# The last token tile on VectorE, and the first chunk of a mixture ahead of maxima and gate

**Trace summary.** One profiled execution on the slowest core, in us unless ns is written; L12 is line 12 of the kernel. 1 busy time (PEld: TensorE's weight loads), 2 busy tenths in 40 slices (PEclk: granted clock), 3 DMA queues, 4 the chain that ended last, 5 costly groups with the idle time before them and its releaser, 6 DMA issues.

```text
span 1505.2 us, 28257 instructions
## 1 busy us (share of the span) xinstructions
PE 1399.6 (93%) x9616; PEld 1023.9 (68%) x9616; DVE 1026.9 (68%) x1894; ACT 790.6 (53%) x1444; POOL 590.6 (39%) x807
## 2 busy tenths in 40 slices
PE   7876899999999999999999999999999999999977
PEld 6644677676676767677676767677676767677655
DVE  3466576767777686767767686767767676777642
ACT  3346364655637464654637465564737465563621
POOL 1111353534344352534344353534435343434333
PEclk9978899999999999999999999999999999999989
DMA  5521112121202112121102112121101112120100
GB/s 158 150 71 59 47 43 64 49 69 49 60 17 68 41 56 62 49 69 49 54 23 70 41 56 62 49 69 44 50 24 68 50 49 69 49 62 21 36 29 28
DMA packets 98364, 84.09 MB, mean 56 GB/s; under 512 B 49440, under 2 KB 62752, under 8 KB 98336
## 3 DMA queue, kind: packets, MB, share of 16 engines
q1 hardware_dynamic: 98336, 83.72, 18.6%
HBM read 58.79 MB, written 20.71 MB: 53 GB/s over the span
## 4 chain that ended last, share of the span: by engine, by line
PE 81%; ACT 6%; DVE 6%; issue 3%; SPq 1%; DMA 1%; POOL 1%; ACTq 0%; POOLq 0%; DVEq 0%
PE g_bank L1013 44%; PE g_bank L1188 10%; PE o_bank L1142 6%; PE s_bank L1116 4%; PE d_bank L1148 4%; PE s_bank L1092 3%; ACT s_bank L613 2%; PE s_bank L1126 2%; ACT pq L612 2%; PE s_bank L1013 2%; ACT buf L501 2%; PE o_bank L1019 2%; PE d_bank L1019 2%; PE s_bank L1019 1%; DVE mm L829 1%
## 5 line engine op out<-in xcount | busy, mean ns | idle before, releaser
L829 DVE TENSOR_REDUCE mm<-s_bank 128x3 f32<-128x462 f32 (+1 forms) x384 | 200.2, 578 | 187.1 <-PE s_bank L1092 187.1
L833 DVE TENSOR_TENSOR pq<-s_bank,pq 128x512 f16<-128x512 f32 x320 | 220.2, 688 | 69.6 <-ACT s_bank L613 68.9
L612 ACT ACTIVATE pq<-s_bank 128x512 f16<-128x512 f32 x320 | 192.3, 601 | 97.6 <-PE s_bank L1120 97.6
L1188 PE MATMUL g_bank<-buf,WkT 128*128 128x512 f32 x768 | 201.7, 413 | 38.4 <-DVE buf L738 38.4
L1013 PE MATMUL g_bank<-xnT,WqT 128*128 128x512 f32 x768 | 202.1, 410 | 3.6 <-DVE xnT L817 2.1
L1188 PEld LDWEIGHTS g_bank<-buf,WkT 128*128 128x128 f32 x768 | 143.0, 194 | 84.0 <-DVE buf L738 40.1
L1013 PE MATMUL g_bank<-WvT,buf 128*128 128x512 f32 x768 | 196.8, 400 | 2.2 <-POOL buf L433 2.2
L613 ACT ACTIVATE s_bank<-s_bank 128x512 f32<-128x512 f32 x320 | 194.7, 609 | 0.0
L1013 PE MATMUL g_bank<-WoT,buf 128*128 128x512 f32 x768 | 193.0, 401 | 0.0
L1013 PE MATMUL g_bank<-WrT,buf 128*128 128x512 f32 x768 | 189.7, 396 | 2.3 <-DVE place L855 2.3
L437 POOL TENSOR_TENSOR buf<-place,buf 128x512 fp32r<-128x512 f32 x64 | 82.7, 1292 | 245.8 <-ACT buf L501 245.8
(11 more groups left out here) (121 smaller groups left out, 2138.9 us busy)
## 6 DMA issues: line engine op xcount, KB each, us to landing
xa<-in_x SPq DMA_DIRECT2D x64, 256.0 KB, 3.6
x<-in_x SPq DMA_DIRECT2D x64, 256.0 KB, 2.8
out<-x SPq DMA_DIRECT2D x48, 256.0 KB, 2.0
k_all<-k_scratch SPq DMA_DIRECT2D x16, 256.0 KB, 2.8
k_low<-k_scratch SPq DMA_DIRECT2D x16, 256.0 KB, 2.9
v_main<-v_scratch SPq DMA_DIRECT2D x16, 256.0 KB, 2.8
place<-x SPq DMA_DIRECT2D x16, 256.0 KB, 2.3
out<-place SPq DMA_DIRECT2D x16, 256.0 KB, 2.0
```

What stands on the lines that cost most here:

```text
L612: nc.scalar.activation(pq[:, n, HI, :], bank[:, :], ACT.Exp, scale=SCALE).then_inc(p_hi, 1)
L829: nc.vector.reduce_max(maxima, scores, AX.X).then_inc(reduced, 1)
L833: nc.vector.tensor_tensor(pq[:, n, LO, :], score_bank[5 * g + n][:, :], pq[:, n, HI, :], ALU.subtract).then_inc(p_lo, 1)
L1188: ins = nc.tensor.matmul(K_BANK[c][:, :], WkT2[:, s, e, cols(c)], buf3[:, m, e, :], start=(e, n) == (0, 0), stop=(e, n) == (C - 1, len(PRO ...
```

**Old kernel.**

- median of 3 runs: 1506.6 us (1502.66 to 1508.21)
- profiled execution: 1507.09 us, span 1505.2 us, mean granted clock 0.977
- TensorE (PE) busy: 1399.6 us, 93%
- VectorE (DVE) busy: 1026.9 us, 68%
- ScalarE (ACT) busy: 790.6 us, 53%
- GpSimd (POOL) busy: 590.6 us, 39%
- chain that ended last: PE 81%, ACT 6%, DVE 6%
- longest wait of PE: 38.4 us, 16 times, before `ffn_k`'s matmuls (L1188) for VectorE's low halves (L738)

**Task.**

```python
# x: (4, 2048, 512), ctx: (4, 154, 512), 16 heads of 32
x = x + tanh(g_xattn) * cross_attention(layernorm(x), ctx)      # Wq, Wk, Wv, Wo
h = layernorm(x)
h_prev = concatenate([zeros, h[:, :-1]], axis=1)                # the token before
xr = mu_r * h + (1 - mu_r) * h_prev
xk = mu_k * h + (1 - mu_k) * h_prev
ffn = sigmoid(xr @ W_r) * (square(relu(xk @ W_k)) @ W_v)
out = x + tanh(g_ffn) * ffn
```

**Change tried.** VectorE normalizes the last token tile itself, with the mean and `rstd` in one `tensor_scalar`, and takes that tile's difference; ScalarE and GpSimd keep the other three. On TensorE the transposition of the last tile stands ahead of `ffn_v(i - 1, 3)` and the maxima of round 4 behind it. On VectorE `gated` of the last tile moves behind the first `xk_low`, and all four reductions of round 4 move behind the mixture. On ScalarE both halves of query 3 follow the last copy into `x2`. Block i's `p_low(i, 0, 4)` stands ahead of `k_relu(i - 1, 3)`, and `ffn_r` waits for its operand chunk by chunk. The first gate's count starts at 1 through an extra memset, so waits on `u_ready` grow by one.

```diff
@@ -153,6 +153,7 @@
         x2_done, x2_ready = sem("x2_done"), sem("x2_ready")
         x2_first, carry_ready = sem("x2_first"), sem("carry_ready")
         diff_ready = sem("diff_ready")
+        xn2_last, diff_last = sem("xn2_last"), sem("diff_last")
         xk_mixed, xk_hi = sem("xk_mixed"), sem("xk_hi")
         xr_mixed, xr_hi = sem("xr_mixed"), sem("xr_hi")
         xk_lo, xr_lo = sem("xk_lo"), sem("xr_lo")
@@ -285,7 +286,7 @@
             def keep_x1(i):
 
                 later(sp, out_stored[TT - 1], 16 * i)
-                sp.wait_ge(xn2_ready, (i + 1) * TT)
+                sp.wait_ge(xn2_last, i + 1)
                 sp.dma_start(kept, x1[:, TT - 1, :]).then_inc(x1_kept, 16)
 
             for u in range(8):
@@ -398,11 +399,15 @@
             nc.gpsimd.memset(v_tail[:, :, :, :, :], 0.0).then_inc(consts_ready, 1)
 
             def norm(which, i, t):
+
                 n = i * TT + t + 1
+                last = which == 1 and t == TT - 1
                 pool.wait_ge(mean_ready[which], 2 * n)
                 nc.gpsimd.tensor_tensor(ve[:, which, t:t + 1], mv[:, which, t, 1:2], eps[:, :], ALU.add).then_inc(var_eps_ready[which], 1)
                 pool.wait_ge(var_eps_ready[which], n)
                 nc.gpsimd.tensor_tensor(rstd[:, which, t:t + 1], ve[:, which, t:t + 1], minus_half[:, :], ALU.pow).then_inc(rstd_ready[which], 1)
+                if last:
+                    return
                 pool.wait_ge(rstd_ready[which], n)
                 nc.gpsimd.tensor_tensor(nb[:, which, t:t + 1], nm[:, which, t:t + 1], rstd[:, which, t:t + 1], ALU.mult).then_inc(norm_ready[which], 1)
 
@@ -440,7 +445,7 @@
 
                 if t == TT - 1:
                     pool.wait_ge(x1_kept, 16 * (i + 1))
-                pool.wait_ge(u_ready, i * TT + t + 1)
+                pool.wait_ge(u_ready, i * TT + t + 2)
                 rows = x1[:, t, :] if t < TT - 1 else kept
                 nc.gpsimd.tensor_tensor(rows, th[t % 2], rows, ALU.add).then_inc(out_ready, 1)
 
@@ -478,7 +483,7 @@
                 difference(i, 0)
                 norm(1, i, 2)
                 norm(1, i, 3)
-                for t in range(1, TT):
+                for t in range(1, TT - 1):
                     difference(i, t)
 
                 pool.wait_ge(xk_mixed, (i + 1) * C)
@@ -568,7 +573,7 @@
                     act.wait_ge(x2_done, i * TT + t - 1)
                 elif pre:
                     act.wait_ge(xT_done, (i + 1) * TT + t + 1)
-                act.wait_ge(norm_ready[1], i * TT + t + 1)
+                act.wait_ge(norm_ready[1], i * (TT - 1) + t + 1)
                 nc.scalar.activation(xn2[t % 2], x1[:, t, :], ACT.Identity, bias=nb[:, 1, t:t + 1],
                                      scale=rstd[:, 1, t:t + 1]).then_inc(xn2_ready, 1)
 
@@ -710,12 +715,11 @@
                     for g in range(G - 1):
                         q_split(i + 1, g, True)
                 for t in range(TT):
-                    norm2(i, t, pre)
-                    if pre and t == TT - 1:
-                        q_high(i + 1, 3, True)
+                    if t < TT - 1:
+                        norm2(i, t, pre)
                     x2_copy(i, t)
                 if pre:
-                    q_copy(i + 1, 3, True)
+                    q_split(i + 1, 3, True)
                 for c in range(C):
                     xk_high(i, c)
 
@@ -803,6 +807,8 @@
             for t in range(2, TT):
                 moments1(0, t)
             values_low(2)
+
+            nc.vector.memset(recip[:, :], 0.0).then_inc(u_ready, 1)
             dve.wait_ge(gates_ready, 1)
             nc.vector.tensor_scalar(gate[:, 2:3], gate_tanh[:, 0:1], 1.0, None, ALU.mult).then_inc(dve_small, 1)
             nc.vector.tensor_scalar(gate[:, 3:4], gate_tanh[:, 1:2], 0.5, None, ALU.mult).then_inc(dve_small, 1)
@@ -866,6 +872,19 @@
                 dve.wait_ge(x1_ready, i * TT + t + 1)
                 moments(1, i, t, x1[:, t, :])
 
+            def norm2_last(i):
+                t = TT - 1
+                dve.wait_ge(rstd_ready[1], i * TT + t + 1)
+                dve.wait_ge(x2_done, i * TT + t - 1)
+                nc.vector.tensor_scalar(xn2[t % 2], x1[:, t, :], mv[:, 1, t, 0:1], rstd[:, 1, t:t + 1],
+                                        ALU.subtract, ALU.mult).then_inc(xn2_last, 1)
+
+            def difference_last(i):
+                dve.wait_ge(diff_ready, (i + 1) * (TT - 1))
+                dve.wait_ge(x2_ready, (i + 1) * TT)
+                nc.vector.tensor_tensor(diff[:, :, N - P:N], x2[:, :, N - P + 1:N + 1], x2[:, :, N - P:N],
+                                        ALU.subtract).then_inc(diff_last, 1)
+
             def keep_carry(i):
                 dve.wait_ge(x2_ready, (i + 1) * TT)
                 dve.wait_ge(x2_first, i + 1)
@@ -873,7 +892,7 @@
 
             def mix_k(i, c):
                 if c == 0:
-                    dve.wait_ge(diff_ready, (i + 1) * TT)
+                    dve.wait_ge(diff_last, i + 1)
                 elif c >= 2:
                     dve.wait_ge(xk_lo, i * C + c - 1)
                 nc.vector.scalar_tensor_tensor(xk_bank[c][:, :], diff[:, c, :], mu[:, 1, c:c + 1], x2[:, c, 0:N], ALU.mult, ALU.add).then_inc(xk_mixed, 1)
@@ -902,10 +921,9 @@
                 xT_low(0, t)
             for r in range(4):
                 reduce_max(0, r)
-            reduce_max(0, 4, (0, 1))
 
             def step(i, ffn, pre):
-                reduce_max(i, 4, (2, 3))
+                reduce_max(i, 4)
                 if ffn:
                     mix_r(i - 1, 0)
                 else:
@@ -925,9 +943,9 @@
                 p_low(i, 0, 1)
                 p_low(i, 0, 2)
                 p_low(i, 0, 3)
+                p_low(i, 0, 4)
                 if ffn:
                     k_relu(i - 1, 3)
-                p_low(i, 0, 4)
                 if not ffn:
                     weight_low(late_units(1))
                 if pre:
@@ -971,15 +989,15 @@
                     reduce_max(i + 1, 3, (2, 3))
                 residual(i, 2, pre)
                 residual(i, 3, pre)
-                if pre:
-                    reduce_max(i + 1, 4, (0, 1))
+                norm2_last(i)
+                difference_last(i)
                 mix_k(i, 0)
+                mix_k(i, 1)
+                xk_low(i, 0)
                 if pre and ffn:
                     gated(i - 1, TT - 1)
-                mix_k(i, 1)
-                xk_low(i, 0)
+                xk_low(i, 1)
                 mix_k(i, 2)
-                xk_low(i, 1)
                 mix_k(i, 3)
                 xk_low(i, 2)
                 xk_low(i, 3)
@@ -1162,11 +1180,14 @@
                 elif pre:
                     pe.wait_ge(q_copied, (i + 1) * G + t + 2)
                 else:
-                    pe.wait_ge(u_ready, i * TT + t - 1)
+                    pe.wait_ge(u_ready, i * TT + t)
                 product(WO_BANK[t][:, :], lambda s, c: buf3[:, s, c, cols(t)], lambda m, c: WoT[:, m, c, :], C, whole).then_inc(wo_done, 1)
 
             def x2_transposed(i, t):
-                pe.wait_ge(xn2_ready, i * TT + t + 1)
+                if t < TT - 1:
+                    pe.wait_ge(xn2_ready, i * (TT - 1) + t + 1)
+                else:
+                    pe.wait_ge(xn2_last, i + 1)
                 if t < 2:
                     pe.wait_ge(attn32_ready, (i + 1) * G)
                 else:
@@ -1184,6 +1205,8 @@
                         before(e)
                     pe.wait_ge(xk_lo, i * C + e + 1)
                     for c in columns:
+                        if e == 0 and c == 1 and queries:
+                            pe.wait_ge(u_ready, i * TT + 1)
                         for n, (s, m) in enumerate(PRODUCTS):
                             ins = nc.tensor.matmul(K_BANK[c][:, :], WkT2[:, s, e, cols(c)], buf3[:, m, e, :],
                                                    start=(e, n) == (0, 0), stop=(e, n) == (C - 1, len(PRODUCTS) - 1))
@@ -1195,10 +1218,9 @@
                 if t < 2:
                     wait_relu(pe, i, t + 2)
                 else:
-                    pe.wait_ge(u_ready, i * TT + t - 1)
-                if t == 0:
-                    pe.wait_ge(xr_lo, (i + 1) * C)
-                product(R_BANK[t][:, :], lambda s, c: buf2[:, s, c, cols(t)], lambda m, c: WrT[:, m, c, :], C).then_inc(r_done, 1)
+                    pe.wait_ge(u_ready, i * TT + t)
+                product(R_BANK[t][:, :], lambda s, c: buf2[:, s, c, cols(t)], lambda m, c: WrT[:, m, c, :], C,
+                        (lambda c: pe.wait_ge(xr_lo, i * C + c + 1)) if t == 0 else None).then_inc(r_done, 1)
 
             def ffn_v(i, t, loop, before=None):
 
@@ -1289,7 +1311,7 @@
                         pe.wait_ge(th_ready, i * TT)
                     query(i + 1, 0, True)
                     if ffn:
-                        pe.wait_ge(u_ready, i * TT - 1)
+                        pe.wait_ge(u_ready, i * TT)
                     query(i + 1, 1, True, at(2, lambda: maxima(i + 1, 0)))
```

(13 more changed lines are left out.)

**Outcome.** Run time went down by 1.8%.

The kernel after takes 1479.2 us (1478.86 to 1480.5), beside 1505.87 us for the kernel before in the same set of runs. The ratio is 0.9823, with an interval of 0.9806 to 0.984: 26.7 us or 1.8% faster. The profiled execution took 1478.86 us, with a span of 1477.0 us and a mean granted clock of 0.979 (before 0.977). PE is busy for 1392.6 us (94%), DVE for 1058.1 us (72%), ACT for 779.5 us and POOL for 579.3 us. The time lies inside the range given, but it is 18 us above the predicted 1461 us.

A forecast was written before the change was run, and what follows sets the result against it. TensorE was taken to bound the kernel, idling at block seams; 2.8 to 3.1 us a block over 14 loop blocks and one before, about 44 us, plus some 2 us in the last block, gave 1461 us, range 1447 to 1482 us.

The forecast's parts named there:

- the chain behind the wait: At each block's seam, rstd, normalization, transposition, copy, difference, two maxima, mixture; the first mixture was to start 1.7 us earlier.
- the third chunk: Behind the seam's wait, VectorE delivers this chunk near 784.8, costing TensorE some 0.5 us.
- The four maxima behind the mixture: On VectorE, 2.3 us of maxima that can hold the sixth round of maxima and mixture of r some 0.3 us.
- the clock term: At every seam, idle time lowers the clock to 0.83: 24 matmuls take 7.39 us, not 5.8 to 6.6; this goes.
- The block ahead of the loop: The one block before the 14 loop blocks, counted with the same gain of 2.8 to 3.1 us.
- the 1.6 us counted: At the seam, first low half ending 2.1 us earlier, against some 0.5 us that the third chunk costs TensorE.
- the norm: VectorE normalizes the last tile at once when rstd is ready at 776.32, by estimate until 777.1.
- The tail of the last block: In the last block, where the same chain is bare, a gain of some 2 us.
- The feared case: VectorE falls 3.5 us a block behind, TensorE waits for maxima and probabilities: 1520 us; chance of slower 0.05.

**Why the prediction was right about the direction and wrong about the size.**

**The main cause.** The kernel is 26.7 us faster, and most of that comes from TensorE idling less at the seam between two blocks. In a usual block it waited 2.20 us for the first low half of the mixture and 0.70 us for probabilities; after the change it waits 0.45 us for the normalized tile, 0.40 and 0.17 us for low halves and 0.50 us for probabilities. That is 2.90 - 1.52 = 1.38 us, and the loop period fell by the same amount, from 85.09 to 83.71 us. Over the 14 loop blocks, with some 3 us of low clock that went with the waits, it makes 22 us of the 28.2 us between the two profiled executions. The new order carries most of it: with the order alone the kernel took 1492.5 us and the period was 84.25 us. The part of the order that moves a relu behind the probabilities' last low half gave 0.2 us of the period; the other moves were not measured one by one. With VectorE's norm and difference alone, in the old order, it took 1504.2 us, since two maxima still stood ahead of the mixture.

**Right in kind: what bounds the seam, and the chain behind the wait.** The prediction followed rstd, normalization, transposition, copy, difference, maxima and mixture, and said that the first mixture starts 1.7 us earlier. It started 1.1 us earlier; 0.5 us of the rest is a norm that took longer than estimated. It also said that the third chunk would hold TensorE by some 0.5 us; it holds it for 0.17 us. The four maxima behind the mixture, counted at up to some 0.3 us, cost TensorE nothing at that place: in the timeline it runs the sixth round of maxima directly behind the mixture's first two columns.

**Wrong: the clock term.** For the shorter wait and the full clock behind it together, the prediction counted 2.8 to 3.1 us a block. About 1.5 us of that was the slow stretch behind the wait, 7.39 us for 24 matmuls, read from a single seam and taken for every seam. That seam was one of two. In 12 of 14 loop blocks before, the same wait of 2.20 to 2.29 us is followed by matmuls at full clock: 5.83 to 5.87 us for 24, and a granted clock of 1.00 around the one looked at. The change took this term away in two blocks, about 3 us in all and not 21 us.

The block ahead of the loop was counted like the others, with 2.8 to 3.1 us, and gave 0.6 us. Its 24 matmuls took 7.15 us behind a wait of 3.46 us before and 7.39 us behind one of 1.80 us after, so there the low clock stayed although the wait was shortened.

**How far the size was luck.** Without the clock term the forecast would have been 1.3 to 1.6 us a block, which holds the measured 1.38 us. The parts of it don't all agree. TensorE's wait for low halves fell by 2.20 - 0.57 = 1.63 us, close to the 1.6 us counted; but a wait of 0.45 us for the normalized tile, which was not counted, stands against it, and the wait for probabilities, where a loss was feared, fell by 0.20 us. Nor does the clock term alone make up the 18 us between the forecast and the time. It was 1.5 us too much in 12 blocks, 18 us, and the block ahead of the loop lacks another 2.3 us; in the profiled executions 4.3 us of the prologue, which the change doesn't explain, come in on the other side.

**What the dip goes with.** In the two kernels with a wait of 2.20 or 2.31 us at the seam, 6 of 28 loop blocks are some 1.4 to 1.5 us longer than their neighbours; in the four whose waits at these seams are all 1.12 us or less, none of 56 is. So in the loop the low clock comes only with the long idle time, but it follows only some of the waits, and what picks the seam stays open. At the seam ahead of the loop it comes in all six kernels, with a granted clock of 0.66 to 0.83 over 10 us and waits of 1.80 to 4.11 us. The Trainium skill, TensorE: Matmul & The Clock Gate, Part 1, says that the clock is set by how busy the array has been of late; the traces agree in so far as, within the loop, only kernels with the long wait show the dip. That equal waits of 2.20 us had a dip in only 2 of 14 blocks is what the traces show beside it. Around one such wait the granted clock was 0.83 over 10 us, a mixture of its two levels, 2.4 and 1.2 GHz.

**Missed in size: the norm.** I had estimated some 0.7 us for the norm on VectorE; it takes 1.25 us, as a difference starts on GpSimd 0.06 to 0.07 us ahead of it in every block. With GpSimd held back it takes 0.55 us. TensorE waits 0.45 us for it. Yet removing the overlap didn't help (1481.7 us, period 83.73 us), because GpSimd's delayed differences became the next thing to wait for. The tail of the last block, where the same chain is bare, was shorter by 1.4 us, beside the 2 us counted; as it lasts between 111.9 and 116.2 us in the six traces, that the change gave this is not shown.

**The other side.** The feared case, VectorE falling 3.5 us a block behind and 1520 us, did not come: VectorE is 72% busy instead of 68%, and TensorE's wait for its probabilities shrank, for the last low half now stands ahead of a relu. With the relu put back ahead of it that wait was 0.70 us again, the period 83.9 us and the time 1485.4 us.

**What to carry to other kernels.**

Before a loss at one point is multiplied by the number of passes, lay the period of every pass side by side; a row from one pass can be the exception, above all where it holds a low clock. Where several things stand ahead of the first piece of an operand that TensorE waits for, move the ones that nobody needs yet behind that piece first: making a step ahead of them shorter gave 0.1 us a block while they stood there, and 0.5 us once they had moved.

**What the runs showed of the hardware.**

- A float32 `tensor_scalar` of 128x512 from SBUF to SBUF takes 0.55 us on VectorE, and 1.25 us when a GpSimd `tensor_tensor` starts 0.07 us ahead of it; GpSimd's pair of operations then takes 2.22 us instead of 2.04 us. VectorE's ends 0.28 us behind GpSimd's first, if that takes the 1.04 us of GpSimd's other differences (763.06 + 1.04 = 764.10, and 763.13 + 1.25 = 764.38). The Trainium skill, SBUF — State Buffer, Who interferes with whom, says that a `tensor_scalar` on VectorE can take the pair of SBUF ports that it shares with GpSimd, and that whichever engine issues first has the pair for its whole instruction while the other is blocked. The trace agrees with it in that the norm, issued second, takes 1.25 us instead of 0.55 us. But it ends 0.28 us behind GpSimd's first operation, and the 0.70 us added are less than the 0.97 us for which that operation was still running (763.13 to 764.10).
- The low clock behind an idle stretch isn't a fixed price: it came behind 2 of 14 waits of some 2.20 us in the loop of one kernel and behind 4 of 14 waits of some 2.3 us in another, each time for about 1.4 to 1.5 us. At the seam ahead of the loop it came in all six kernels, behind waits of 1.80 to 4.11 us.
